# Transposed attention tile interleaved by pairs, stored in 256-byte pieces and loaded in 8 KB rows; uncertainty flag read during the second keep

**Trace summary.** The page is one execution under the profiler, slowest core; times in us unless marked ns, Lnnn a source line. Parts: engine busy times, 40 slices in busy tenths (PEclk is TensorE's granted clock), DMA queues, the critical chain, the costliest instruction groups (busy, mean ns, idle before and its releaser), DMA issues.

```text
span 2875.5 us, 37209 instructions
## 1 busy us (share of the span) xinstructions
PE 2398.3 (83%) x10308; PEld 2100.8 (73%) x10308; DVE 2355.4 (82%) x5445; ACT 1844.6 (64%) x1331; POOL 1047.3 (36%) x2952
## 2 busy tenths in 40 slices
PE   5689999999999999997977988688588888887534
PEld 3578888888888888886866877577577777776534
DVE  5388888888888888888449888898898888888984
ACT  3777777776787777874086677376476677665520
POOL 0232222222223222322024455555354455456442
PEclk9889999999999999999988999899799999999767
DMA  4245666555665556655645555456366556663424
GB/s 157 68 144 155 178 193 177 167 169 167 190 189 166 169 163 182 193 167 169 186 147 165 158 159 168 125 165 187 96 191 178 166 152 173 191 181 110 121 80 113
DMA packets 227824, 458.03 MB, mean 159 GB/s; under 512 B 24225, under 2 KB 79073, under 8 KB 211105
## 3 DMA queue, kind: packets, MB, share of 16 engines
q1 hardware_dynamic: 227488, 454.62, 54.4%
HBM read 297.24 MB, written 157.29 MB: 158 GB/s over the span
## 4 chain that ended last, share of the span: by engine, by line
issue 41%; PE 17%; DVE 12%; POOLq 11%; DMA 9%; DVEq 6%; POOL 3%; SPq 1%
PE psA L609 11%; POOLq L442 11%; DVEq L796 5%; DMA AT<-t_s 5%; PE psR L590 4%; DMA t_s<-M 4%; DVE cand L894 2%; DVE M L887 2%; DVE M L1063 1%; DVE E L1070 1%; SPq L357 1%; DVE M L1019 1%; POOL thr L476 1%; POOL frac L452 1%; POOL frac L457 1%
## 5 line engine op out<-in xcount | busy, mean ns | idle before, releaser
L609 PE MATMUL psA<-XA,AT 128*128 128x256 f32 x4096 | 1014.8, 410 | 286.4 <-DMA AT<-t_s 286.4
L609 PEld LDWEIGHTS psA<-XA,AT 128*128 128x128 f32 x4096 | 957.6, 306 | 348.6 <-DMA AT<-t_s 311.9
L711 ACT ACTIVATE sink<-E,thr 128x4096 uint8<-128x4096 f32 x192 | 712.5, 3711 | 186.0 <-DVE thr L872 111.0
L718 ACT ACTIVATE sink<-E,thr 128x4096 uint8<-128x4096 f32 x192 | 712.5, 3711 | 15.1 <-issue 0.4
L1063 DVE STREAM_TRANSPOSE M<-E 128x2048 f32<-128x2048 f32 x128 | 475.1, 3712 | 45.2 <-issue 44.6
L590 PE MATMUL psR<-XA,adj 128*128 128x257 f32 x2048 | 465.2, 382 | 0.0
L590 PE MATMUL psR<-XB,adj 128*128 128x256 f32 x2048 | 459.6, 383 | 2.2 <-DMA adj<-adj_dram 2.2
L590 PEld LDWEIGHTS psR<-XB,adj 128*128 128x128 f32 x2048 | 394.4, 193 | 59.1 <-DMA adj<-adj_dram 2.6
L590 PEld LDWEIGHTS psR<-XA,adj 128*128 128x128 f32 x2048 | 389.1, 191 | 58.2
L755 ACT ACTIVATE E<-E,negmax 128x4096 f32<-128x4096 f32 x64 | 237.0, 3704 | 297.6 <-DVE negmax L1114 297.6
L463 POOL TENSOR_TENSOR walk<-power 128x2 f32<-128x2 f32 x192 | 85.6, 446 | 841.3 <-ACT power L726 841.3
(11 more groups left out here) (162 smaller groups left out, 2256.3 us busy)
## 6 DMA issues: line engine op xcount, KB each, us to landing
adj<-adj_dram SPq DMA_DIRECT2D x512, 256.0 KB, 3.2
t_s<-M SPq DMA_DIRECT2D x128, 1024.0 KB, 5.1
AT<-t_s SPq DMA_DIRECT2D x512, 256.0 KB, 6.9
qt<-q_s SPq DMA_DIRECT2D x64, 128.0 KB, 9.4
XB<-x_dram SPq DMA_DIRECT2D x4, 1024.0 KB, 9.1
z_s<-z_t SPq DMA_DIRECT2D x32, 128.0 KB, 8.4
q_s<-kq_t SPq DMA_DIRECT2D x32, 128.0 KB, 7.8
v_s<-v_t SPq DMA_DIRECT2D x32, 128.0 KB, 7.7
```

The costliest lines, as they stand in the source:

```text
L609: last = nc.tensor.matmul(psA[:, 0:D], lhs[:, h, j], XA[:, jt, 0:D], start=(jt == 0), stop=(jt == NT - 1))
L711: nc.scalar.activation(sink[:], E[G % 3][:], ACT.Relu, bias=thr[p], scale=-1.0, accum_out=rsum[p])
L718: nc.scalar.activation(sink[:], E[G % 3][:], ACT.Sign, bias=thr[p], scale=-1.0, accum_out=ssum[p]).then_inc(sums_ready[role], 1)
```

**Timings so far.**

- time, median of 3 runs: 2874.55 us (2874.3 to 2880.89)
- profiled execution's own time: 2877.32 us
- its span in the profile: 2875.5 us
- PE busy (matmul): 2398.3 us, 83%
- DVE busy (VectorE): 2355.4 us, 82%
- ACT busy (ScalarE): 1844.6 us, 64%
- DMA packets, bytes: 227824, 458.03 MB
- time of the q1 packets, share of 16 engines' span: 54.4%

**Computes.**

```python
def _top_p_attention(X, W1, W2, W3):
    q = X @ W1.T @ W2.T
    k = X @ W3.T
    probs = jax.nn.softmax(q @ k.T / TAU, axis=-1)
    idx = jnp.argsort(-probs, axis=-1)
    sp = jnp.take_along_axis(probs, idx, axis=-1)
    cs = jnp.cumsum(sp, axis=-1)
    keep_sorted = cs - sp < TOP_P            # TOP_P = 0.9
    mask = zeros.at[rows, idx].set(keep_sorted)
    A = probs * mask
    return A / jnp.maximum(A.sum(-1, keepdims=True), 1e-12)

h = jnp.maximum(_layernorm(x, axis=-1), 0.0)
R = S + eye(N);  R = R / R.sum(-1, keepdims=True)    # S = adj
Z, Xf, Xa = 0, h, h
for n in range(2):
    A = _top_p_attention(Xa, W1, W2, W3)
    Xf = R @ Xf
    Xa = A @ Xa
    Z = Z + Xf @ U1[n].T + Xa @ U2[n].T
return x + layernorm(h + Z) * ln_g + ln_b
```

**Patch.** The transposed tile is laid out anew. Before, element (r, j) of a block row was written at r x 16 + j, so that neighbours of one 32-block were 16 elements apart in M and in AT; now two blocks are interleaved, neighbours are 2 elements apart, and a run of 64 elements (256 bytes) holds two blocks. The store of a half is four DMAs, one for each 32 partitions, that put these runs in DRAM so that each of AT's rows is 8 KB in one piece; the load of a half is one DMA of such rows in place of four with 2 KB pieces. The semaphore counts follow. The flag's last reduction signals a semaphore, the second `keep` is issued, and only then the flag is waited for and read.

```diff
-        t_s = scratch("t_s", (2, 2, 4, P // 4, 4, 512))
+        t_s = scratch("t_s", (2, 2, P // 4, 4, CH // 2, 4, 64))
...
-                    sp.wait_ge(at_in[h][G % 2], 64 * (G // 2))
-                sp.dma_start(t_s[G % 2, h].rearrange("b c a x -> (b c) (a x)"),
-                             M[:, h * HALF:(h + 1) * HALF]).then_inc(m_stored[h], 16)
+                    sp.wait_ge(at_in[h][G % 2], 16 * (G // 2))
+                for b in range(4):
+                    sp.dma_start(t_s[G % 2, h, :, :, :, b, :].rearrange("c a j x -> c (a j) x"),
+                                 M[32 * b:32 * b + 32, h * HALF:(h + 1) * HALF].rearrange("c (j x) -> c j x", x=64)
+                                 ).then_inc(m_stored[h], 16)
...
-                sp.wait_ge(m_stored[h], 16 * (G + 1))
+                sp.wait_ge(m_stored[h], 64 * (G + 1))
...
-                for a in range(4):
-                    sp.dma_start(AT[32 * a:32 * a + 32, h * HALF:(h + 1) * HALF].rearrange("c (b x) -> c b x", b=4),
-                                 t_s[G % 2, h, :, :, a, :].rearrange("b c x -> c b x")).then_inc(at_in[h][G % 2], 16)
+                sp.dma_start(AT[:, h * HALF:(h + 1) * HALF],
+                             t_s[G % 2, h].rearrange("c a j b x -> a c (j b x)")).then_inc(at_in[h][G % 2], 16)
...
-            lhs = AT[:, :].rearrange("p (h m j) -> p h j m", h=2, j=CH)
+            lhs = AT[:, :].rearrange("p (h i m j) -> p h i j m", h=2, i=CH // 2, j=2)
...
-                pe.wait_ge(at_in[h][G % 2], 64 * (G // 2 + 1))
+                pe.wait_ge(at_in[h][G % 2], 16 * (G // 2 + 1))
...
-                    last = nc.tensor.matmul(psA[:, 0:D], lhs[:, h, j], XA[:, jt, 0:D],
+                    last = nc.tensor.matmul(psA[:, 0:D], lhs[:, h, j // 2, j % 2], XA[:, jt, 0:D],
...
-            turned_to = M[:, :].rearrange("p (h a r j) -> p h j a r", h=2, a=4, j=CH)
+            turned_to = M[:, :].rearrange("p (h a i r j) -> p h i j a r", h=2, a=4, i=CH // 2, j=2)
...
                 V.transpose(turned_to[:, h], E[G % 3][:, h * HALF:(h + 1) * HALF].rearrange(
-                    "p (j a r) -> p j a r", j=CH, a=4)).then_inc(turned, 1)
+                    "p (i j a r) -> p i j a r", i=CH // 2, j=2, a=4)).then_inc(turned, 1)
...
-                        v.wait_ge(m_stored[0], 16 * G)
+                        v.wait_ge(m_stored[0], 64 * G)
...
-                        v.wait_ge(m_stored[1], 16 * G)
+                        v.wait_ge(m_stored[1], 64 * G)
...
-                    gather_all()
-                    fence()
+                    gather_all().then_inc(flag_ready, 1)
+                    keep(G, ekeep, 1)
+                    v.wait_ge(flag_ready, G + 1)
                     flag = gathered()
-                    keep(G, ekeep, 1)
```

More of the change, by code:

```diff
@@ L191, in adj_preln_kernel @@
         thr_ready = sem("thr_ready")
+        flag_ready = sem("flag_ready")
         turned = sem("turned")
@@ L946, in gather_all @@
             def gather_all():
-                V.tensor_reduce(anyi[0:1, 0:1], anyf[0:1, :], AX, ALU.max)
+                return V.tensor_reduce(anyi[0:1, 0:1], anyf[0:1, :], AX, ALU.max)
             def gathered():
```

**Predicted.** TensorE was taken to bound the first step, VectorE most of the second. Savings of 110 us there and perhaps 20 in the first, less 48 of waits, made about -85 us: 2790 us, range 2690 to 2930.

**Effect.** The edit cost 31.0% of the run time.

The changed kernel takes 3768.43 us, median of 4 runs (3763.38 to 3772.16), against 2874.43 us before: a ratio of 1.3102, 95% interval 1.308 to 1.3124, so 894 us slower. The profiled execution took 3772.16 us, with a span of 3770.4 us.

What follows compares the result with a forecast made beforehand.

Steps and rivals of the forecast that it cites:

- The sum: Whole kernel: -130 us from VectorE's savings and +48 us of waits for the store, about -85 us.
- The price of a 256-byte piece: Store of a tile, 8192 pieces: an estimated 28 ns each, keeping the DMA engines busy for 14 us a tile.
- The price of a 2 KB packet: DMA packets: 132 ns each, from 16 engines x 8 us / 966; at worst a 256-byte piece takes the same.
- The rival: Store pieces cost 60 ns or more, 31 us a tile; TensorE waits for AT, near 2960 us; slower overall 0.38.
- The transposes: VectorE, each tile: a 2048-column transpose falls from 3712 to about 2348 ns, saving 2 x 1.36 us a tile.
- The flag: VectorE before the second keep: 47.3 us of idle time from the flag read goes, 0.7 us a tile.
- VectorE's wait for the store: Overwriting the first half of M, second step: waits of 1.5 us a tile come back, 48 us.

**Why the prediction was wrong.**

The main cause of the 31% is the new load. One DMA of 1 MB whose source has 4 as its outermost dimension moved at 103 GB/s with 25.4% of the 16 DMA engines' time, as much as four engines give. TensorE's wait for the loaded tile rose from 286 to 1187 us, which is the size of the whole loss of 894 us. With the load alone put back into four DMAs of 32 outermost, and the 8 KB rows kept, the kernel took 3022 us: 746 us of the loss gone. The other way round, the old kernel with only its loads cut so that 4 is outermost took 3263 us in one run, at 102 GB/s and 26.3%.

With the load put back 147 us remain. As far as the runs show, they come from the new store: from each of its DMAs reading only 32 partitions. The old kernel with its store cut into four by partitions, in 8 KB rows, took 3019 us; cut into four by columns, over all 128 partitions, it took 2880, against 2876 uncut. The 256-byte pieces show no cost beside it.

Point by point:

- **The sum left the load out.** It priced what the change removes on VectorE and what the store adds, and the load, fewer DMAs with larger rows, was taken as free. This is the step that failed. The load cost 746 us: from its issue to the matmuls it was 17.9 us in a tile of the first step, where it had been 9.6. The diff shows the reason: the outermost dimension of the load's source goes from 32 to 4.
- **The price of a 256-byte piece.** An estimated 28 ns, with 60 ns as the way to a slower kernel. Measured: 17 ns of an engine, so 8.7 us of the 16 engines a tile and not 14. The price of a 2 KB packet beside it was read too low: of the 966 packets 105 are under 512 bytes and the share is 106.4%, which makes some 158 ns and not 132. That changes nothing in the sum. The rival, a kernel near 2960 us through oversubscribed engines, had the right end, TensorE waiting for AT, by a mechanism that isn't there: the engines' packet time fell from 54.4% to 42.5% of the span while the kernel got slower. Its price didn't follow from its own terms either: 31 us and 0.60 x 39 us in a tile of 39 are 15 us too much, some 480 us over the first step's 32 tiles and not 85. A tile did get 15 us longer there, but mostly by the load, so that this comes near is luck. With 2 KB pieces and the same split by partitions the kernel was no faster (3041 against 3021 us, the latter with 256-byte pieces and faster transposes), and TensorE's wait for AT was the same (434 and 431 us). The 512 bytes for line rate that the Trainium skill asks for ("DMA: Bandwidth & Descriptors", Specifications) played no part that shows here; 256-byte pieces from 128 partitions were not tried.
- **The transposes.** Estimated to fall to the time of a contiguous pass, 2348 ns; measured 2310, from 3712. That was right. In the first step it was to count little, perhaps 20 us together with the flag: with the transposes' step of 2 alone, and the old DMAs, a tile of the first step took 38.2 us in place of 39.5, so some 40 us over 32 tiles, with TensorE at 96%. What it would give in the second step, where most was expected, isn't measured, since there no run had the fast transposes and the old DMAs on the right numbers. Between two kernels that both store by partitions, one with slow transposes and 2 KB pieces, one with fast transposes and 256-byte pieces, a tile of the second step took 44.5 and 44.0 us.
- **The flag.** The 47.3 us of idle time before the second keep were counted as gone. They went, and 40.6 us came back before the next transpose (44.6 to 85.2); with the late read alone the kernel took 2870.83 us against 2874.07, ratio 0.9989 (0.9976 to 1.0001). Reading later moved the wait behind the keep; it didn't take it away.
- **VectorE's wait for the store.** Counted as 1.5 us a tile of the second step, 48 us. It rose there from 26.8 to 80.1 us, 1.7 us a tile, so the term was right. But the store's delay is paid a second time, by TensorE, through the load that follows it, and that was not counted.

Why is a slower store or load paid in full? In the first step the kernel goes round a loop: attention matmuls, adjacency matmuls, which free the buffers that SyncE waits for before it issues the next adjacency pieces, then on the same queue the store, the load, and the attention matmuls again. In a tile of it, from the store's issue to the matmuls it took 15.0 us before and 27.5 after, and over the whole step a tile went from 39.5 to 54.7 us. VectorE's saved time doesn't lie on that path any more. In one tile of the changed kernel its second transpose ended at 1045.49 us, and SyncE issued the store at 1056.31, after the adjacency pieces:

```profile
1043.18 2.31 DVE L1065 STREAM_TRANSPOSE M<-E 128x2048 f32<-128x2048 f32 x1
```

In the kernel before, SyncE waited for transposes for 68.0 us between 500 and 1300 us; in the changed kernel the profile shows no such wait in that stretch. The second step, where the prediction put most VectorE time on the path, lost almost as much: a tile went from 42.4 to 54.9 us, with VectorE busy for 997 of 1600 us from 2000 to 3600 us.

**What to carry to other kernels.**

Before a DMA is reshaped, look at the outermost dimension of both sides and at how many partitions it spans: here 4 outermost cost 746 us and 32 of 128 partitions 143 us, while between 256-byte and 2 KB pieces, both from 32 partitions, no cost could be seen. A low DMA share beside a long wait for a DMA is the sign of a transfer on few engines: look at the share in a window in which only that transfer runs. An idle time in front of an instruction is a gain only if what ends it goes away, not if the instruction is moved ahead of it.

**What the runs showed of the hardware.**

- A transpose of 128 x 2048 takes 3712 ns when it writes every 16th element and 2310 ns when it writes every second; the weight loads that read the same tile fell from a mean of 306 to 221 ns with it, while 32 of the matmuls they belong to took 7.22 us before and 7.20 after (second half of a tile), so that gave next to nothing.
- With loads whose outermost dimension is 4, VectorE's idle time before the next tile's first transpose grew, where it waits for nothing that the profile shows: from 44.6 to 179.7 us with only the loads cut so, and to 246.0 us in the changed kernel, against 85.2 with the late flag read alone. A branch on the flag lies there. In 58 of the 64 gaps of the changed kernel a packet of the instruction queue (q14) moves, in the shorter ones of the kernel before in 1 of 64. That the branch waits for its instructions behind the load's packets fits this, but isn't shown.
- TensorE's granted clock from 120 to 1300 us was 0.99 of the full 2.4 GHz before and 0.85 after, a mix of that level and 1.2 GHz. In one tile it was 0.50, so 1.2 GHz, from 1020 to 1033 us, that is while TensorE waited and in the first 3 us of its matmuls, and 1.00 from 1033 us on; the tile's first 32 attention matmuls, after 14.87 us of idle time, took 8.63 us where after 1.13 us, in the kernel before, they took 7.42. It is a small addition: TensorE's busy time rose by 43.5 us in all.
